# Compact table of 20 sums, later mask of tile 3, and the softmax's sum halved on GpSimd

## What was changed

`pairs` also writes a second, compact table `first` with the 20 sums that can be among the best 8, by four further additions on GpSimd, and the first MAX8 of `take` reads its 20 places where it read 41 of `cand`. In steps 1 to 24 the sum over 16 exponentials is made by four halving additions on GpSimd, ahead of `weigh`; the reciprocal stays on VectorE, moved from the end of `rank` group 1 into `rank` group 2. The two last sums stay on VectorE. `take` also waits for the subtraction (`drop`) of the tile before. The whole mask of tile 3 is built later in GpSimd's queue, behind `low_of_x2t(1)`.

```diff
-TOP8 = 1 + max(n for n, s in enumerate(SLOTS) if (s // TOPK + 1) * (s % TOPK + 1) <= 8)
+FIRST_RECTS = [(0, 1, 8), (1, 1, 4), (2, 2, 2), (4, 4, 1)]
+FIRST = sum(ni * nj for _, ni, nj in FIRST_RECTS)
...
             def pairs(t, b):
-                for i0, ni, nj in RECTS:
-                    o = cand[:, b, :, slot:slot + ni * nj].rearrange("p h (i j) -> p h i j", j=nj)
...
+                for table, rects in ((cand, RECTS), (first, FIRST_RECTS)):
+                    slot = 0
+                    for i0, ni, nj in rects:
+                        o = table[:, b, :, slot:slot + ni * nj].rearrange("p h (i j) -> p h i j", j=nj)
...
+            def sum_top(t):
+                at_least(pool, zrec_ready, t)
+                pool.wait_ge(e16_ready, t + 1)
+                pool.tensor_tensor(z8[:], e16[:, :, 0:8], e16[:, :, 8:16], ALU.add).then_inc(halved, 1)
+                pool.wait_ge(halved, 3 * t + 1)
+                pool.tensor_tensor(z4[:], z8[:, :, 0:4], z8[:, :, 4:8], ALU.add).then_inc(halved, 1)
+                pool.wait_ge(halved, 3 * t + 2)
+                pool.tensor_tensor(z2[:], z4[:, :, 0:2], z4[:, :, 2:4], ALU.add).then_inc(halved, 1)
+                pool.wait_ge(halved, 3 * t + 3)
+                pool.tensor_tensor(zsum[:].rearrange("p (h o) -> p h o", o=1), z2[:, :, 0:1], z2[:, :, 1:2],
+                                   ALU.add).then_inc(z_step, 1)
...
                 if live(-1) and live(0):
+                    sum_top(i - 1)
                     weigh(i - 1)
...
             whole_mask(2, 0)
-            whole_mask(3, 1)
             residual(1, 1)
             mean_of(1)
             rstd_of(1)
             low_of_x2t(1)
+            whole_mask(3, 1)
...
                 if h0 == 0:
                     dve.wait_ge(cand_ready, t + 1)
-                n = {h: signal(dve.max(best[:, h, 0:8], cand[:, b, h, 0:TOP8]), sb_) for h in hs}
+                    at_least(dve, drop_ready, t)
+                n = {h: signal(dve.max(best[:, h, 0:8], first[:, b, h]), sb_) for h in hs}
...
-                    if live(-1):
-                        rank(i + 1, 1 - b, b, 1, None, lambda: sum_top(i - 1), lambda: one_over_sum(i - 1))
-                    else:
-                        rank(i + 1, 1 - b, b, 1)
+                    rank(i + 1, 1 - b, b, 1)
...
-                if live(1):
+                if live(1) and live(-1):
+                    rank(i + 1, 1 - b, b, 2, lambda: one_over_sum(i - 1))
+                elif live(1):
                     rank(i + 1, 1 - b, b, 2)
```

More of the change, by code:

```diff
@@ L52 @@
 assert SLOTS == [i * TOPK + j for i in range(TOPK) for j in range(TOPK) if (i + 1) * (j + 1) <= TOPK]
-TOP8 = 1 + max(n for n, s in enumerate(SLOTS) if (s // TOPK + 1) * (s % TOPK + 1) <= 8)
+FIRST_RECTS = [(0, 1, 8), (1, 1, 4), (2, 2, 2), (4, 4, 1)]
+FIRST = sum(ni * nj for _, ni, nj in FIRST_RECTS)
+assert FIRST == sum((i + 1) * (j + 1) <= 8 for i in range(TOPK) for j in range(TOPK))
 def graph_and_experts(nc, x, adj_t, wself_t, wnb_t, wcomb, bcols, bcomb, wq_t, keys_t, down_t, up, out):
@@ L140, in graph_and_experts @@
         cand = sb("cand", [P, 2, HEADS, S])
+        first = sb("first", [P, 2, HEADS, FIRST])
         cvec = cand[0:1].rearrange("p b h s -> p (b h s)")[:, 0:3 * D].rearrange("p (n d) -> p n d", n=3)
@@ L153, in graph_and_experts @@
         zsum = sb("zsum", [P, HEADS])
+        z8 = sb("z8", [P, HEADS, 8])
+        z4 = sb("z4", [P, HEADS, 4])
+        z2 = sb("z2", [P, HEADS, 2])
         zrec = sb("zrec", [P, HEADS])
@@ L219, in graph_and_experts @@
             sem("drop_ready"), sem("e16_ready"), sem("taken_ready"), sem("z_step"), sem("zrec_ready"))
-        up_kept = sem("up_kept")
+        up_kept, halved = sem("up_kept"), sem("halved")
         steps = [sem("steps_even"), sem("steps_odd")]
@@ L393, in pairs @@
                 pool.wait_ge(ranked, 4 * t + 4)
-                slot = 0
-                for i0, ni, nj in RECTS:
-                    o = cand[:, b, :, slot:slot + ni * nj].rearrange("p h (i j) -> p h i j", j=nj)
[L397 to L401, removed]
+                for table, rects in ((cand, RECTS), (first, FIRST_RECTS)):
+                    slot = 0
+                    for i0, ni, nj in rects:
+                        o = table[:, b, :, slot:slot + ni * nj].rearrange("p h (i j) -> p h i j", j=nj)
+                        sx = s16[:, b, 0, :, i0:i0 + ni].rearrange("p h (i o) -> p h i o", o=1)
+                        sy = s16[:, b, 1, :, 0:nj].rearrange("p h (o j) -> p h o j", o=1)
+                        last = pool.tensor_tensor(o, sx.to_broadcast([P, HEADS, ni, nj]),
+                                                  sy.to_broadcast([P, HEADS, ni, nj]), ALU.add)
+                        slot += ni * nj
                 last.then_inc(cand_ready, 1)
```

## The program it belongs to

```python
q = (x2 @ W_q).reshape(b, n, 2, 8, 128).transpose(2, 0, 1, 3, 4)
sim = jnp.einsum('pbnhd,hkpd->pbnhk', q, keys)          # 2 x 8 heads x 128 keys per row
sx, ix = jax.lax.top_k(sim[0], 16)
sy, iy = jax.lax.top_k(sim[1], 16)
all_scores = (sx[..., :, None] + sy[..., None, :]).reshape(b, n, 8, 256)
scores, pk_idx = jax.lax.top_k(all_scores, 16)
h = jnp.einsum('bnd,bnhkd->bnhk', x2, down_embed[pk_idx])
h = jax.nn.softmax(scores, axis=-1) * gelu(h)
out = x1 + jnp.einsum('bnhk,bnhkd->bnd', h, up_embed[pk_idx])
```

## The kernel as it stood

| what | value |
|---|---|
| median of 3 runs | 462.66 us (462.52 to 462.83) |
| the profiled execution's own time / its span | 462.9 us / 461.1 us |
| PE busy | 422.4 us (92%) |
| DVE busy | 439.0 us (95%) |
| ACT busy | 355.1 us (77%) |
| POOL busy | 291.4 us (63%) |
| granted PE clock, mean | 0.98 of full |

### Profiler output for the unedited kernel

One profiled execution on the slowest core, in us unless ns is written; L12 is line 12 of the kernel. 1 busy time (PEld: TensorE's weight loads), 2 busy tenths in 40 slices (PEclk: granted clock), 3 DMA queues, 4 the chain that ended last, 5 costly groups with the idle time before them and its releaser, 6 DMA issues.

```text
span 461.1 us, 10893 instructions
## 1 busy us (share of the span) xinstructions
PE 422.4 (92%) x2703; PEld 292.3 (63%) x2703; DVE 439.0 (95%) x3114; ACT 355.1 (77%) x634; POOL 291.4 (63%) x622
## 2 busy tenths in 40 slices
PE   1799899999999999999999999999999999997626
PEld 1588557766776677667766776677667766674215
DVE  5775979999999999999999999999999999999995
ACT  3756448888889888988898889888988898847531
POOL 4656434656865676668657766686577666765553
PEclk9999999999999999999999999999999999999857
DMA  8996801355235523552355235523552360000001
GB/s 283 385 417 230 312 4 44 129 173 173 61 134 184 173 63 133 184 170 72 127 183 181 72 116 184 182 75 112 183 180 76 113 208 24 25 1 12 14 11 35
DMA packets 21069, 62.67 MB, mean 136 GB/s; under 512 B 2395, under 2 KB 16526, under 8 KB 17806
## 3 DMA queue, kind: packets, MB, share of 16 engines
q1 hardware_dynamic: 21006, 61.98, 38.7%
HBM read 55.42 MB, written 3.41 MB: 128 GB/s over the span
## 4 chain that ended last, share of the span: by engine, by line
DVE 37%; PE 24%; POOL 20%; issue 9%; ACT 6%; SPq 2%; DMA 2%; POOLq 0%; ACTq 0%; DVEq 0%
DVE rest L880 9%; DVE s L875 7%; DVE s L885 6%; PE ob_bank L1182 5%; PE sim_ps L1207 5%; POOL cand L399 5%; DVE rem L903 4%; DVE rem L913 4%; DVE top L908 2%; DVE top L898 2%; PE agg_ps L1156 2%; POOL mask L489 2%; PE agg_ps L1155 2%; POOL prob L427 2%; ACT inv L601 2%
## 5 line engine op out<-in xcount | busy, mean ns | idle before, releaser
L1156 PE MATMUL agg_ps<-hi,mask 128*128 128x257 f16 x650 | 146.7, 273 | 0.0
L1155 PE MATMUL agg_ps<-lo,mask 128*128 128x256 f16 x625 | 139.8, 273 | 0.0
L880 DVE MATCH_REPLACE8 rest<-s,sim_sb 128x128 f32<-128x128 f32 x416 | 110.0, 275 | 0.0
L875 DVE MAX8 s<-sim_sb 128x8 f32<-128x128 f32 x416 | 89.3, 276 | 1.0 <-ACT sim_sb L645 1.0
L885 DVE MAX8 s<-rest 128x8 f32<-128x128 f32 x416 | 89.6, 277 | 0.0
L645 ACT ACTIVATE sim_sb<-sim_ps,wsim_scale 128x512 f32<-128x512 f32 x104 | 70.8, 681 | 18.7 <-PE sim_ps L1207 18.7
L1207 PE MATMUL sim_ps<-wsim_hi,x2t_hi 128*128 128x512 f16 x208 | 79.8, 383 | 2.4 <-DVE wsim_lo L846 1.9
L1207 PE MATMUL sim_ps<-wsim_lo,x2t_hi 128*128 128x512 f16 x208 | 79.3, 381 | 0.0
L1156 PEld LDWEIGHTS agg_ps<-hi,mask 128*128 128x128 f16 x650 | 65.2, 100 | 7.7
L1155 PEld LDWEIGHTS agg_ps<-lo,mask 128*128 128x128 f16 x625 | 61.2, 98 | 7.1 <-issue 0.2
L1207 PE MATMUL sim_ps<-wsim_hi,x2t_lo 128*128 128x512 f16 x208 | 62.3, 381 | 0.0
(11 more groups left out here) (158 smaller groups left out, 819.4 us busy)
## 6 DMA issues: line engine op xcount, KB each, us to landing
raw<-in_adj_t SPq DMA_DIRECT2D x25, 1664.0 KB, 7.1
x_cur<-in_x SPq DMA_DIRECT2D x25, 128.0 KB, 6.9
out_x<-out_sb SPq DMA_DIRECT2D x25, 128.0 KB, 6.3
xs_cur<-xs SPq DMA_DIRECT2D x24, 128.0 KB, 7.1
xs<-in_x SPq DMA_DIRECT2D x3, 768.0 KB, 7.4
x<-in_wq_t SPq DMA_DIRECT2D x4, 512.0 KB, 11.0
raw<-in_adj_t SPq DMA_DIRECT2D x2, 832.0 KB, 8.5
x<-in_keys_t SPq DMA_DIRECT2D x4, 256.0 KB, 11.9
```

Of the source, the lines that this page charges most:

```text
L875: done = [signal(dve.max(best[k][:, 0:8], sim_sb[:, b, q]), sb_) for k, q in enumerate(rows)]
L880: done[k] = signal(dve.match_replace(rest[:, k], best[k][:, 0:8], sim_sb[:, b, q], TAKEN), sb_)
L1155: pe.matmul(agg_ps[b][:, 0:D], mask[:, b, c], lo[:, c], start=False, stop=False)
L1156: mm = pe.matmul(agg_ps[b][:, 0:D + 1], mask[:, b, c], hi[:, c, 0:D + 1], start=(c == 0), stop=(c == T - 1))
```

## On the chip

The edit saved 2.2% of the run time.

The changed kernel takes 453.05 us (median of 6 runs, 451.96 to 454.05) where the kernel before takes 463.06 us in the same set of runs (median of 6, 462.52 to 464.48). The ratio is 0.978, with a 95% interval of 0.975 to 0.980: 10 us less.

What follows compares the result with a forecast made beforehand. VectorE was taken as the limit in the middle of the run, with TensorE soon taking over; 6.7 (steps) + 1.8 (start) - 0.8 (end) = 7.7 us off 462.66 gave 455.0 us, range 452.3 to 457.8 us.

Steps and rivals of the forecast that it cites:

- VectorE's savings: Each middle step: MAX8 over 21 fewer columns saves about 0.19 us, the removed reduction about 0.2 us; together 0.37 us.
- The cap by TensorE: Middle steps: TensorE, idle 0.2 to 0.3 us a step, soon limits; only 0.28 us a step counted, 6.7 us.
- GpSimd's eight additions: Each step, about 254 ns each: four fall into the residual's wait, four halvings (1.2 us) into 1.31 us before the variance.
- The way to a slower kernel: Halvings take 2 us, delaying variance and next tile's similarities; steps grow 0.1 us, about 464 us; chance of slower 0.03.
- The start: At the kernel's start, building tile 3's mask later removes TensorE's wait for VectorE's subtraction: 1.8 us saved.
- The end gives back: At the kernel's end, four extra additions precede the subtraction that the last take now awaits: about 0.8 us lost.

Runs made afterwards that it cites:

- the kernel with the lighter ranking: The changed kernel, but the first MAX8 of each ranked row reads 96 of its 128 similarities; 449.16 us in one run.

## Review

### Why the prediction was right, and which term was too small

The change made the kernel 10.0 us faster (463.06 to 453.05 us); forecast were 7.7 us and 455.0 us, with 452.3 to 457.8 as the range, which holds the time.

**The main cause.** VectorE set the pace of every middle step, with no idle time in 100 us, and the change takes 0.37 us of work off it in each. The 22 steps between the aggregate means of tiles 3 and 25 fell from 15.33 to 14.95 us, 8.23 us in all. With the compact table alone a step fell by 0.18 us (kernel time 459.5 against 463.3 us), with the sum on GpSimd alone by 0.20 us (459.3 us), and together by 0.37: the two are simply additive.

**VectorE's savings, 0.19 and 0.2 us a step: right.** They were worked out from MAX8's price of 1.1 ns a column and the spacing that the reduction took up, and 0.18 and 0.20 us came of them. The kernel before has the reduction's spacing at 0.19 us (from 206.78 to the next start at 206.97).

**The cap by TensorE: the step that was off.** The forecast counted only 0.28 of the 0.37 us, because TensorE was busy for 98.52 of 100 us and so seemed to leave 0.2 to 0.3 us a step. It leaves more. With VectorE relieved by a further 0.50 us a step (the first MAX8 of each row over 96 of 128 columns), the step stopped at 14.88 us and VectorE waited for TensorE in each, 0.30 us as recorded and 0.40 us by spacing: the cap exists, but it lies 0.45 us under the old step, not 0.28. The term should have been 0.37 us a step, 8.9 us over the forecast's 24 steps in place of 6.7, and by this count 2.2 us of the missing 2.3 are this. TensorE's busy share misled because its matmuls are recorded longer than the spacing at which they start: the similarity matmuls start every 0.22 us and are recorded as 0.38 us long, and TensorE's one wait in each step, for the aggregate mean that hangs on VectorE, comes right behind them. The last two of these matmuls and the two transposes behind them took 1.08 us from start to start before, 0.72 us after the change and 0.65 us where TensorE never waits, so the wait was 0.43 us, and the profile counted 0.21 us of it as idle. The Trainium skill, "Perfetto Trace Analysis", section "Tensor Engine Instruction (MATMUL, LD_WEIGHTS)", says that the profiler computes the end of a TensorE instruction from its size and a delay of SBUF; the traces agree, as half of a true wait lay under such ends.

**GpSimd's eight additions: right.** The table's four were to fall into the wait for the residual, which shrank from 2.62 to 1.76 us. The halvings were put at 1.2 us in a wait of 1.31 us; they took 1.18 us, the wait went to nothing, and the variance still starts 3.34 us after the residual. The way to a slower kernel, a chain of 2 us that delays the next tile, didn't come.

**The start: right.** 1.8 us were forecast, 1.97 measured; with the later mask alone, 1.96, and the kernel took 460.6 against 463.3 us. VectorE's subtraction with two inputs took 3.25 us beside GpSimd's mask pass and 1.28 us without it.

**The end gives back: right in size, incomplete in cause.** Forecast were 0.8 us for the last take, which waits behind GpSimd's four extra additions and the subtraction of the top values behind them. VectorE does stall there for 1.02 us. The last stretch was 44.93 us before and 44.82 after, and so shows 0.11 us of the 0.94 us that belong to it (an estimate: three takes at 0.18 us and two sums at 0.20 us). But with that wait taken out alone the stretch was 44.85 us: 8 us of TensorE warm-up hang on the same subtraction. With the warm-up cut from 22 to 16 multiplications as well, it was 44.37 us. The timelines before and after account for the loss. Counted from the last aggregate mean, the subtraction started only 0.36 us earlier than before, since the four additions (0.88 us) now stand ahead of it where it had waited 0.55 us for VectorE; and the warm-up behind it took 0.24 us more (7.80 in place of 7.56 us, at a granted clock of 0.62 in place of 0.64). That is read from the timelines; no run here moved the subtraction alone.

### What to carry to other kernels

When one engine has no idle time over many steps, price its work by the spacing of its instructions and add the savings up; then ask where the next engine takes over, and find that point by making the first engine lighter still, or by the spacing of the next engine's instructions around its waits, not by its busy share. Work may go to an engine on the loop's path if it fits into a wait that another engine ends: compare the new chain's length with that wait, and look afterwards whether the instruction behind it moved. Here a long GpSimd pass beside a VectorE instruction with two inputs cost most of its own length (1.97 of 2.32 us), and a place beside one-input instructions cost nothing.

### What the runs showed of the hardware that was not expected

The changed kernel's profiled run records MAX8 over 128 columns at 376 ns in the mean, the run before at 276, and yet four of them are spaced alike. VectorE's timelines, before and then after:

```profile
202.39 0.84 DVE L875 MAX8 s<-sim_sb 128x8 f32<-128x128 f32 x4
203.16 0.06 DVE L880 MATCH_VALUE_LOAD rest<-s,sim_sb 128x8 f32 x1
```

```profile
204.81 0.97 DVE L896 MAX8 s<-sim_sb 128x8 f32<-128x128 f32 x4
205.59 0.29 DVE L949 RECIPROCAL zrec<-zsum 128x8 f32<-128x8 f32 x1
```

Four take 0.77 and 0.78 us to the next start. The recorded length grew within that one run, from 287 ns before 60 us to 340 between 60 and 110 us and 395 between 200 and 300 us, and the kernel with the lighter ranking, otherwise the same, recorded 278 ns. What made the records longer stays open; the spacing is what the engine's time is read from.
